# Selection matrix made by ScalarE, row sums added once, and a new order of the prologue in a gated depool and feed-forward kernel

### What is the reference?

```python
def xattn(h, patches, lens, W, b, g_res, g_init):          # patches: 1024 x 512 per batch
    h = rmsnorm(h, g_res) @ W.T + b
    hp = rmsnorm(patches, g_init)[..., :256]
    depool[p] = exp(-dt) * depool[p - 1] + exp(-0.001) * hp[p]    # scan over the patches
    boundary[cumsum(lens) - 1] = 1
    plug = clip(cumsum(boundary) - 1, 0, 1023)
    return depool[plug] + h

x = x + tanh(g_xattn) * xattn(layernorm(x), ctx, mask, W_in, b_in, g_res, g_init)
x = x + tanh(g_ffn) * (layernorm(x) @ W.T + b + (layernorm(x) @ V) @ C.T)
```

### What was edited?

It touches five things.

- `make_pick` moves from VectorE (one comparison) to ScalarE: the square of (count - wanted index), and then Relu(1 - square), which is 1 where the two are equal and 0 elsewhere (the first partition has constants of its own, for counts of 0 and 1).
- The sums of the rows below are added to `own_rows` once for each group of four batches (`merge_below`, on VectorE, at the end of the loop's turns 2 and 6). `spread` then needs one product for batches 2 to 7, and still two for 0 and 1.
- The low part of the bias is made by GpSimd into `bias_lo`, and ScalarE copies half of it into `bias_rows`; VectorE no longer does it. `decay(0)` takes the bias straight from a one-row product and doesn't wait for the split.
- In the prologue x1 of half 1 (`residual(1)`) and its statistics come ahead of the statistics of halves 4 and 5; TensorE does `attend(3)`, `gather(1)`, `decay(1)`, `spread(1)` in this order; two groups of idle products (`keep_warm(2)`) are gone; `attend(1)` starts on its high part ahead of the low one.
- In the loop `dp_low` stands where `make_pick` stood on VectorE.

```diff
 # ScalarE
+            def make_pick(b):
+                wait(act, "plug_mm", b + 1)
+                wait(act, "pick_done", b)
+                A.activation(apart[:], plug_ps[:], ACT.Square, bias=far_by).then_inc(s["apart_done"], 1)
+                wait(act, "apart_done", b + 1)
+                wait(act, "g_done", 2 * b - 2)
+                A.activation(pick[:, b % 2].rearrange("p j t -> p (j t)"), apart[:], ACT.Relu, bias=near_by, scale=-1.0
+                             ).then_inc(s["pick_done"], 1)
...
-            root1_half(0)
             dp_high(0)
             high1(2)
-            A.mul(b2_b, b2_b, tg[:, 1:2]).then_inc(s["b2_scaled"], 1)
+            make_pick(0)
+            root1_half(0)
+            act.wait_ge(s["bias_low"], 1)
+            act.wait_ge(s["bias_hi"], 1)
+            A.copy(bias_rows[P // 2:, :], bias_lo[P // 2:, :]).then_inc(s["bias_split"], 1)
+            root1_half(1)
             high1(3)
+            scale(1)
             ctx_squares(1)
             ctx_root(1)
-            root1_half(1)
-            scale(1)
-            high1(4)
             high2(0)
             root1(1)
+            high1(4)
             scale(2)
-            root2(0)
             act.wait_ge(s["w2_ready"], 1)
             A.copy(w2_hi[:], w2_f[:]).then_inc(s["w2_hi_ready"], 1)
+            root2(0)
+            A.mul(b2_b, b2_b, tg[:, 1:2]).then_inc(s["b2_scaled"], 1)
...
                 if i % 2 == 1 and b + 1 < B:
                     dp_high(b + 1)
+                    make_pick(b + 1)
 # VectorE
-            def make_pick(b):
-                wait(dve, "plug_mm", b + 1)
-                wait(dve, "g_done", 2 * b - 2)
-                V.tensor_scalar(pick[:, b % 2].rearrange("p j t -> p (j t)"), plug_ps[:], 1.0, q_next[:, 0:1],
-                                ALU.max, ALU.is_equal).then_inc(s["pick_done"], 1)
+            def merge_below(n):
+                if n == 0:
+                    dve.wait_ge(s["plug_mm"], 2)
+                wait(dve, "expanded", n + 1)
+                V.tensor_tensor(
+                    own_rows[:, n], own_rows[:, n],
+                    rows_below[:, n].unsqueeze(1).unsqueeze(3).to_broadcast([P, TPB, HI, LO // TPB]),
+                    ALU.add).then_inc(s["merged"], 1)
...
-            dve.wait_ge(s["bias_hi"], 1)
-            V.tensor_tensor(bias_rows[P // 2:, :], b1_b[P // 2:, :], bias_rows[P // 2:, :].bitcast(F32), ALU.subtract
-                            ).then_inc(s["bias_split"], 1)
             sums1(0)
-            make_pick(0)
+            dp_low(0)
             recip1_half(0)
-            dp_low(0)
...
+            sums1(1)
             dve.wait_ge(s["totals"], 1)
             V.tensor_scalar(beyond[:], total_ps, float(P), None, ALU.is_gt).then_inc(s["flag_in"], 1)
-            sums1(1)
             residual(0)
             recip1_half(1)
+            sums1(2)
...
-            sums1(2)
             sums1(3)
             low2(0)
             recip1(1)
-            scale_ctx(1)
...
+            scale_ctx(1)
             sums2(0)
+            residual(1)
+            recip2(0)
             sums1(4)
-            for i in range(1, H + 2):
+            sums1(5)
+            dp_low(1)
+            sums2(1)
+            recip1(2)
+            for i in range(2, H + 2):
...
                 if i % 2 == 1 and b + 1 < B:
-                    make_pick(b + 1)
+                    dp_low(b + 1)
...
-                if i % 2 == 1 and b + 1 < B:
-                    dp_low(b + 1)
...
+                if i == 2:
+                    merge_below(0)
+                if i == 6:
+                    merge_below(1)
 # GpSimd
             low1(1)
+            pool.wait_ge(s["bias_hi"], 1)
+            G.tensor_tensor(bias_lo[:], b1_b, bias_rows[:].bitcast(F32), ALU.subtract).then_inc(s["bias_low"], 1)
             low1(2)
             low1(3)
             add_x(1)
             low1(4)
-            pool.wait_ge(s["b2_scaled"], 1)
-            add_bias(0)
             add_x(2)
             pool.wait_ge(s["w2_hi_ready"], 1)
             G.tensor_tensor(w2_lo[:], w2_f[:], w2_hi[:].bitcast(F32), ALU.subtract).then_inc(s["w2_split"], 1)
+            pool.wait_ge(s["b2_scaled"], 1)
+            add_bias(0)
 # TensorE
             def spread(b):
                 wait(pe, "expanded", b // 4 + 1)
-                wait(pe, "pick_done", b)
+                wait(pe, "apart_done", b)
...
+                if b > 1:
+                    wait(pe, "merged", b // 4 + 1)
+                last = T.matmul(plug_ps[:], chosen, own_rows[:, b // 4].rearrange("p j h a -> p (j h a)"), start=True,
+                                stop=b > 1)
+                if b < 2:
+                    last = T.matmul(plug_ps[:].rearrange("p (j h a) -> p j h a", j=TPB, h=HI), chosen,
+                                    rows_below[:, 0].unsqueeze(1).unsqueeze(3).to_broadcast([P, TPB, HI, LO // TPB]),
+                                    start=False, stop=True)
...
             decay(0)
-            keep_warm(2)
             attend_first(True)
             spread(0)
-            pe.wait_ge(s["half_made"], 1)
-            pe.wait_ge(s["bias_split"], 1)
-            add_row_bias()
-            attend(1)
+            attend_second()
...
             last.then_inc(s["w2_corr"], 1)
-            keep_warm(2)
...
             last.then_inc(s["w2_mean"], 1)
-            for i in range(1, H + 2):
+            attend(3)
+            gather(1)
+            pe.wait_ge(s["half_made"], 1)
+            pe.wait_ge(s["bias_split"], 1)
+            decay(1)
+            spread(1)
+            for i in range(2, H + 2):
```

More of the change, by code:

```diff
@@ L33 @@
 XR = 4
-C_DEC, C_CORN, C_Q, C_EPS, C_END = 0, P, 2 * P, 2 * P + QT, 2 * P + QT + 2
+C_DEC, C_CORN, C_Q, C_EPS, C_NEAR, C_END = 0, P, 2 * P, 2 * P + QT, 2 * P + QT + 2, 2 * P + QT + 4
 M_SAME, M_LESS, M_BLOCK, M_RESET, M_SEL, M_TOT, M_END = 0, HI, 2 * HI, 2 * HI + 4 * LO, 2 * HI + 6 * LO, 2 * HI + 6 * LO + 4, 2 * HI + 6 * LO + 4 + P
@@ L59, in build_gated_depool_ffn @@
         eps, eps_sq = con[:, C_EPS:C_EPS + 1], con[:, C_EPS + 1:C_EPS + 2]
+        far_by, near_by = con[:, C_NEAR:C_NEAR + 1], con[:, C_NEAR + 1:C_NEAR + 2]
         msk = sb("msk", [P, M_END], F16)
@@ L69, in build_gated_depool_ffn @@
         bias_rows = sb("bias_rows", [P, D], F32R)
+        bias_lo = sb("bias_lo", [P, D], F32R)
         idle_w = sb("idle_w", [P, 2 * D], BF16)
@@ L142, in build_gated_depool_ffn @@
         pick = sb("pick", [P, 2, TPB, P], F32R)
+        apart = sb("apart", [P, S])
         far = in_sb[:].rearrange("p i c -> p (i c)")
@@ L186, in build_gated_depool_ffn @@
                  "w2_gated", "w2_mean", "w2_ready", "w2_hi_ready", "w2_split", "gb_scaled", "ginit_up", "b2_scaled",
-                 "bias_hi", "bias_split", "lens_read", "ends", "idx", "hots", "counted", "bounds", "own", "inrow", "inrow_up", "inrow_kept", "expanded",
+                 "bias_hi", "bias_low", "bias_split", "lens_read", "ends", "idx", "hots", "counted", "bounds", "own", "inrow", "inrow_up", "inrow_kept", "expanded", "merged",
                  "totals", "flag_in", "flag_set",
-                 "ctx_sqd", "ctx_std", "ctx_r", "u_done", "dp_mm", "dph_done", "dpl_done", "plug_mm",
+                 "ctx_sqd", "ctx_std", "ctx_r", "u_done", "dp_mm", "dph_done", "dpl_done", "plug_mm", "apart_done",
                  "pick_done", "stats1", "std1_s", "s1_done", "xt_hi_done", "xt_lo_done", "a_done", "t_done", "tx_done",
@@ L580, in _ @@
             V.tensor_copy(flag[:], flag_ps).then_inc(s["flag_set"], 1)
+            scale_ctx(1)
             sums2(0)
+            residual(1)
+            recip2(0)
             sums1(4)
-            for i in range(1, H + 2):
+            sums1(5)
[3 more added lines that the diff above has]
+            for i in range(2, H + 2):
                 b = i // 2
-                if 1 < i <= H and i != H - 1:
+                if i <= H and i != H - 1:
                     low2(i - 1)
@@ L601, in _ @@
                     sums2(i)
-                if i % 2 == 1 and b + 1 < B:
-                    dp_low(b + 1)
                 if i % 2 == 1 and b + 2 < B:
                     recip1(b + 2)
-                if i > 1:
-                    finish(i - 2, by_tile=i == H + 1)
+                finish(i - 2, by_tile=i == H + 1)
                 if i == 5:
+                    wait(dve, "apart_done", 4)
                     V.tensor_copy(inrow_ps[:, LO:], inrow[:, 1]).then_inc(s["inrow_up"], 1)
@@ L740, in keep_warm, with attend_second @@
                     T.matmul(b_ps[1][:].rearrange("p j d -> p (j d)"), idle_w[:, 0:P], idle_w[:], start=True, stop=True)
+            def attend_second():
+                wait(pe, "xt_hi_done", 2)
+                for x in (xt_hi, xt_lo):
+                    if x is xt_lo:
+                        wait(pe, "xt_lo_done", 2)
+                    for j in (0, 1):
+                        for k in range(KB):
+                            for w in (w1_hi, w1_lo) if x is xt_hi else (w1_hi,):
```

(37 more changed lines are left out.)

### Where does the old version spend its time?

How to read it: one execution, slowest core, us unless ns; L and a number is a source line. 1 busy time by engine, 2 the same in 40 slices (tenths; PEclk the granted TensorE clock), 3 DMA queues, 4 the chain that set the end, 5 groups by cost and what they waited for, 6 DMA issues and landing times.

```text
span 88.0 us, 1866 instructions
## 1 busy us (share of the span) xinstructions
PE 78.9 (90%) x602; PEld 70.1 (80%) x602; DVE 76.8 (87%) x180; ACT 51.6 (59%) x132; POOL 63.8 (73%) x61
## 2 busy tenths in 40 slices
PE   4993899999699999999989999999999999998900
PEld 1262768678599999899969998999899989897800
DVE  1279899999989999999999999899989796999820
ACT  0699919865996739673946396649753343333000
POOL 6302954699999998999698969988999672855000
PEclk9999999999999999999999999999999999999997
DMA  1999999999998960392303030303030320023351
GB/s 13 304 379 388 390 408 406 400 408 404 408 389 327 332 261 11 35 345 97 119 0 119 11 119 0 119 0 119 18 113 0 119 90 29 36 90 119 123 183 62
DMA packets 6827, 16.05 MB, mean 182 GB/s; under 512 B 896, under 2 KB 1408, under 8 KB 6816
## 3 DMA queue, kind: packets, MB, share of 16 engines
q1 hardware_dynamic: 6384, 15.44, 46.7%
q10 hardware_dynamic: 432, 0.47, 2.1%
HBM read 11.71 MB, written 4.19 MB: 181 GB/s over the span
## 4 chain that ended last, share of the span: by engine, by line
PE 54%; DVE 24%; ACT 7%; issue 6%; DMA 4%; DVEq 0%; ACTq 0%
PE a_ps L750 17%; PE b_ps L803 17%; PE t_ps L778 7%; PE g_ps L790 6%; DVE x_sb L433 5%; DVE bn L411 4%; DMA first_sb<-in_first 4%; DVE out_sb L457 3%; PE dp_ps L813 3%; PE plug_ps L825 2%; DVE pick L480 1%; PE plug_ps L826 1%; ACT L336 1%; DVE dp_lo L472 1%; DVE x1t_lo L437 1%
## 5 line engine op out<-in xcount | busy, mean ns | idle before, releaser
L690 POOL TENSOR_TENSOR xt_lo<-in_sb,xt_hi 128x512 fp32r<-128x512 f32 x16 | 20.6, 1292 | 10.7 <-ACT xt_hi L305 5.6
L685 POOL TENSOR_TENSOR out_sb<-x_sb,second_sb 128x512 f32<-128x512 f32 x16 | 20.7, 1291 | 4.3 <-DVE x_sb L433 4.3
L695 POOL TENSOR_TENSOR t_sb<-t_sb,in_sb 128x512 f32<-128x512 f32 x15 | 19.4, 1292 | 0.7 <-ACT t_sb L314 0.7
L328 ACT CAST x1t_hi<-t_ps 128x512 fp32r<-128x512 f32 x16 | 9.4, 588 | 17.9 <-PE t_ps L778 17.9
L750 PE MATMUL a_ps<-w_hi,xt_hi 128*128 128x256 f32 x60 | 18.6, 310 | 0.0
L803 PE MATMUL b_ps<-w_hi,x1t_hi 128*128 128x256 f32 x62 | 17.4, 281 | 0.0
L803 PE MATMUL b_ps<-w_lo,x1t_hi 128*128 128x256 f32 x62 | 17.2, 277 | 0.0
L803 PE MATMUL b_ps<-w_hi,x1t_lo 128*128 128x256 f32 x62 | 17.2, 277 | 0.0
L750 PE MATMUL a_ps<-w_hi,xt_lo 128*128 128x256 f32 x60 | 16.8, 280 | 0.0
L750 PE MATMUL a_ps<-w_lo,xt_hi 128*128 128x256 f32 x60 | 16.7, 279 | 0.0
L314 ACT ACTIVATE t_sb<-a_ps,s 128x256 f32<-128x256 f32 x30 | 12.5, 467 | 3.3 <-PE a_ps L750 2.0
(11 more groups left out here) (119 smaller groups left out, 160.7 us busy)
## 6 DMA issues: line engine op xcount, KB each, us to landing
in_sb<-in_x SPq DMA_DIRECT2D x16, 512.0 KB, 9.1
out_x<-out_sb SPq DMA_DIRECT2D x15, 256.0 KB, 2.1
ctx_sb<-in_ctx SPq DMA_DIRECT2D x8, 256.0 KB, 7.5
second_sb<-in_second SPq DMA_DIRECT2D x1, 384.0 KB, 6.3
first_sb<-in_first ACTq DMA_DIRECT2D x1, 258.0 KB, 3.1
gb_sb<-in_gain_bias SPq DMA_DIRECT2D x1, 256.0 KB, 5.3
out_x<-out_sb SPq DMA_DIRECT2D x2, 128.0 KB, 2.9
con<-in_consts ACTq DMA_DIRECT2D x1, 131.0 KB, 4.8
```

What stands on the lines that cost most here:

```text
L328: A.copy(x1t_hi[:, i % 2], t2_ps[:]).then_inc(s["hi2"], 1)
L685: G.tensor_tensor(out_sb[:, i], x1_sb[:, i % 3], b2_b.unsqueeze(1).to_broadcast([P, 2, D]), ALU.add).then_inc(s["x1b_done"], 1)
L690: G.tensor_tensor(xt_lo[:, i % XR], xt_sb[:, i], xt_hi[:, i % XR].bitcast(F32), ALU.subtract).then_inc(s["xt_lo_done"], 1)
L695: G.tensor_tensor(t_sb[:, i % TR], t_sb[:, i % TR], x_sb[:, i], ALU.add).then_inc(s["tx_done"], 1)
```

### How long did it take before?

| | before |
|---|---|
| time, median of 3 runs | 89.71 us (89.48 to 89.97) |
| the profiled execution, its own time | 90.14 us |
| its span in the profile | 88.0 us |
| PE busy | 78.9 us (90%) |
| DVE busy | 76.8 us (87%) |
| ACT busy | 51.6 us (59%) |
| POOL busy | 63.8 us (73%) |
| chain that ended last, by engine | PE 54%, DVE 24%, ACT 7%, issue 6%, DMA 4% |
| one 128x512 copy from PSUM on ACT (L328), mean | 588 ns |
| one 128x512 subtraction on POOL (L690), mean | 1292 ns |
| one 128x512 statistics operation on DVE (L411), mean | 703 ns |

### Did it help?

The edit cost 5.1% of the run time.

The kernel after takes 94.25 us (median of 4 runs, 94.06 to 94.46), the kernel before 89.59 us in the same comparison. The ratio is 1.051, with a 95% interval of 1.047 to 1.056: the change makes the kernel slower by 4.7 us.

A forecast was written before the change was run, and what follows sets the result against it. The prediction took VectorE to bound the kernel from 11.4 to 23.8 us, then TensorE with VectorE full beside it. Sum: 89.7 - 2.0 (prologue) - 1.3 (products) - 0.7 (VectorE) + 0.7 (stalls) = 86.4 us, between 85.3 and 88.0.

The forecast's parts named there:

- Two stalls for the merge: Loop: merging the rows comes behind a half's finish, just ahead of its spread; two TensorE stalls, about 0.7 us together.
- ScalarE, said not to be the next limit: Loop: ScalarE takes on 1.2 us a batch, but was busy only 13.20 of 20 us, so isn't the next limit.
- a stage that I had called almost wholly VectorE's: Prologue, 11.4 to 23.8 us: the chain of waits was said to run almost wholly through VectorE.
- The prologue: Prologue: VectorE loses 3.7 us of work ahead of x1 of half 1; estimated gain 2.0 us.
- The loop's second products: Loop, on TensorE: six spreads lose their second product, 0.21 us each, 1.3 us saved.
- VectorE relieved: Second group's rows and tail: VectorE drops 0.65 us a batch and stops holding TensorE up, about 0.7 us saved.
- The way to a slower kernel: Loop: ScalarE delivers t late, TensorE waits 0.6 us in each of seven batches, 4.2 us, giving 90.6 us; slower: chance 0.05.

### Why was the prediction wrong?

I forecast 86.4 us, faster, and measured was 94.25 us, slower. The main cause is the merge of the row sums, standing on VectorE between x1 of a half and the spread that needs it, with the clock that falls behind its stall. With the selection matrix back on VectorE and the merge kept the kernel took 91.6 and 91.8 us in the executions near full clock; with the merge gone too it took 89.0 us, even less than the 89.6 us of the kernel before. The merge costs about 2.7 us net, and the clock that falls behind its stall another 1.3 us. The second cause is the selection matrix on ScalarE, worth 1.2 us with the merge in place. It is not small by itself: from the 89.1 us with both undone, the matrix alone brings the median to 92.3 us and the merge alone to 92.4, in part because with either alone the clock falls too: by the mean clocks in two of four executions with the merge alone, and in all four with the matrix alone.

- **Two stalls for the merge, put at about 0.7 us together.** This is the step that failed most. They are 1.96 and 1.42 us, 3.4 together. I took the merge to wait only for the finish of the half ahead of it. But the same x1 of half 2 releases both sides: on TensorE the transposition and the scan, 29.15 to 30.41 us in the trace of after, and on VectorE the reciprocal, the context's scaling, the statistics, the finish and the merge, 29.01 to 32.22 us. 3.2 us of work can't be hidden behind 1.3 us. The sum could have been made from the durations of before, except for the merge's own: 0.68 us alone, 0.82 to 1.60 us when it starts while GpSimd is in an operation.
- **The clock, not in the forecast at all.** Behind the first stall the granted clock was 0.50 for 2.5 us, and 12 products took 2.56 us instead of 1.39. With idle products at two places where TensorE stands still the time was 93.0 us instead of 94.25, though nothing else was changed.
- **ScalarE, said not to be the next limit, since it was busy for 13.2 of 20 us.** This was wrong in the prologue, where the share of a later stretch says nothing. The two operations take 1.35 us from the first's start to the next instruction. They stand ahead of the scaling and the high part of x1, all in one order; TensorE waited 1.06 us for the second selection matrix and 1.20 us for x1 of half 2. Near full clock the kernel takes 92.9 us with the matrix on ScalarE (and idle products added) and 91.7 with it on VectorE: 1.2 us. With the clock lost in both it is 94.25 against 93.0. From 55 to 75 us ScalarE (15.08 of 20 us busy) holds nobody up, and TensorE is busy for all 20. The sign was there: the trace of the kernel before has ScalarE on the chain from 17.01 us on, in a stage that I had called almost wholly VectorE's (start us, duration us, what ran):

```profile
17.01 0.47 ACT t_sb L314
17.47 0.51 ACT xt_hi L305
17.98 0.49 ACT x1t_hi L328
```

- **The prologue, put at 2.0 us earlier.** The mechanism was right at its first point, and most of the lead was then given back. TensorE began the transposition of half 1 at 22.77 us instead of 23.77, and at 21.94 with merge and matrix undone. But ScalarE's list was not moved with it: it made the high part of half 1 at 24.42 us against 24.52 in the kernel before, and the next half came only 0.5 us earlier. In the measured time the new order with the bias split is worth 0.7 us.
- **The loop's second products, put at 1.3 us.** Right, as far as the traces show it: with the merge kept and the matrix on VectorE the kernel is 4.72 us later at the spread of the seventh turn than with both undone, and 4.51, 4.26 and 4.03 us later at the next ones. So one product fewer gives back 0.2 to 0.25 us a batch.
- **VectorE relieved, 0.7 us.** About half of it was there. Around the second group's rows the transpositions of halves 5 and 6 start 3.79 us apart instead of 4.12, 0.3 us less, and the second stall follows at once. In the tail there was nothing: from x1 of half 13 to the end of the last VectorE operation the kernel takes 10.8 us both before and after.
- **The way to a slower kernel** that I named, ScalarE late with t in every batch, isn't what happened. It was late once, in the prologue, and the larger loss was elsewhere.

The sum: order and bias -0.7, merge near full clock +2.7, matrix on ScalarE +1.2, clock +1.3, together +4.5 us of the 4.7 measured. Each term is the difference of two neighbours on one way from the kernel before to the kernel after, so that the sum comes out is no check, and the shares depend on the way. I estimate that they are known to some 0.3 us: the spread of each kernel is 0.2 us or more, and only two executions of the kernel with the merge kept and the matrix on VectorE were near full clock.

### What carries over to other kernels?

When an operation is moved or added on an in-order engine, don't ask only how full the engines are: find the event that releases both the waiting engine's path and the operation's, and add up both paths from there. Six products saved at 0.21 us each don't pay for two operations that make TensorE stand still for 3.4 us, since the stall is paid at full price and can be paid once more at the lower clock. When one engine's prologue is shortened, look at the lists of the others for the same half: here the next wait, for ScalarE, gave most of the gain back. (A kernel with ScalarE's list reordered as well was not run.)

### What did the runs show of the hardware?

- The merge, a VectorE operation with both operands in SBUF, and a GpSimd operation didn't run together: 0.68 us alone against 1.25 us with GpSimd at work when it starts, and the GpSimd operations behind it stretch from 1.29 to 1.74 and 1.47 us. With the matrix back on VectorE the first merge's end at 30.16 us is that of the GpSimd operation (29.61) plus 0.55 us, and the same 0.55 us is found at both merges of the kernel with the merges moved (28.87 to 29.42 and 49.74 to 50.29 us) and at both of after (31.67 to 32.22 and 51.29 to 51.84 us), though its own duration was anything from 0.83 to 1.60 us: the merge begins its work when GpSimd ends its own. It holds the other way too: the GpSimd operation that starts during a merge ends 1.1 to 1.2 us behind the merge's end. The Trainium skill ("SBUF — State Buffer", SBUF: two separate sides) calls the port pair that the two engines share an exclusive lock, not a split of bandwidth; by that rule, the trace agrees. The bias subtraction that the change took from VectorE may be another case: 1.00 us for 64x256, where a 128x256 one with an operand in PSUM took 0.40. It ended at 12.39 us, 0.28 us behind the end of a GpSimd operation at 12.11.
- A gap of under a microsecond may or may not go with a fall of the clock. In two profiled executions with TensorE busy for 0.24 and 0.38 us of the microsecond from 16 us on, the clock fell to 0.50 behind it; in that of after, with 0.33 us, it didn't. In the kernel before TensorE was busy for 0.23 us of the microsecond from 23 us on, and the clock stayed at 1.00. Two idle products in the gap aren't a sure cure: with them, and TensorE busy for 0.84 and 0.61 us of the two microseconds from 16 us on, it fell in the profiled one of four executions of one kernel (mean clock 0.972, the others 0.997 to 0.999) and in none of four of another.
- Not every difference between executions of one program is the clock. The kernel before, at a mean clock of 0.989 to 1.000, took 89.4 to 90.9 us in 13 executions. A mean clock under 1 needn't have cost anything either: with merge and matrix undone the granted clock of the profiled execution leaves 1.00 only after 85 us, when TensorE has no work left.
